# Expert rows added to the output by an accumulating scatter, in place of a result list that is gathered at the end

## The chip, the cores and the metric

The kernel runs on one core of a Trainium2 chip. The metric is the device time of one launch in microseconds (us), and lower is better. The engines are PE (TensorE), DVE (VectorE), ACT (ScalarE), POOL (GpSimd) and SP (SyncE, which here only issues DMAs).

## The reference

Four layers run one after the other over 6250 nodes of 256 features: a relational graph sum, a routed feed-forward block, a second graph layer and a mixture of eight experts. The change touches only the last.

```python
def _L1_ffn_ref(x, Wg, bg, bias, W1, b1, W2, b2):        # x: the layer norm of the third layer's result
    gate_logits = x_flat @ Wg + bg + bias
    topk_vals, topk_idx = jax.lax.top_k(gate_logits, TOP_K)          # 2 of 8 experts for each node
    topk_w = jax.nn.softmax(topk_vals, axis=-1)
    combine = (jax.nn.one_hot(topk_idx, NUM_EXPERTS, dtype=x.dtype) * topk_w[..., None]).sum(axis=1)
    h = jax.nn.relu(jnp.einsum('td,edh->teh', x_flat, W1) + b1)      # 256 -> 512
    y = jnp.einsum('teh,ehd->ted', h, W2) + b2                       # 512 -> 256
    out = jnp.einsum('ted,te->td', y, combine)
...
x = x + _L1_ffn_ref(...)
```

## The kernel before

The nodes are worked on in 49 blocks of 128. In the third layer's stage, which also makes the gates, `hand_over` gives every node two slots, one in the region of each of its two experts. POOL scatters the block's normed rows (tile `h`) to those slots of the DRAM tensor `sorted_d` with two indirect DMAs (`sort_rows`). So each expert's rows end up next to each other. What a node has before the experts' share (its third-layer result and the weighted second biases) goes to the DRAM tensor `first_d`.

After the last block DVE works out the list of tiles (`make_tiles`): 106 tiles of 128 sorted rows, each of one expert, with the expert's number and the first row of each tile in `tile_i`. POOL fills the end of each expert's last tile with pad rows by 8 more indirect DMAs (`L630`). Then comes the tile stage, a software pipeline over the tiles j with two of each buffer (q = j % 2):

- SP (`load_tile`, L510) loads tile j's 128 rows into `tok[q]`.
- PE does, for each j, three things in this order: `turn_tokens` turns tile j over (L1563), `tile_hidden` makes the hidden layer of tile j-1 (L1826, 16 matmul records), `tile_output` makes the result of tile j-2 (L1834, 8 records).
- ACT copies the turned rows (`tokens_turned`, L1515), applies the relu to tile j-1 (`tile_relu`, L1523) and issues the store of tile j-2's result (`store_result`, L1529).
- DVE takes tile j-2's result out of PSUM (`take_result`, L1363) and then copies tile j's expert weights out of the resident `arena` (`tile_weights`: first weights L1354, first bias L1355, second weights L1356). One semaphore, `r_w`, tells PE and ACT that all three are there.

The results go to the DRAM list `result_d`. SP also reads all of `first_d` into SBUF (`rows_acc`), by one DMA that it issues behind the first two tile loads. After the last store POOL gathers, for each of the 49 blocks, the two result rows of each node (L639, 98 indirect DMAs). DVE multiplies them by their gates and adds them to `rows_acc` (`add_rows`, L1384), and SP writes each block to `out`.

Every engine runs its own program in order, and waits are on semaphores. So what stands behind a waiting instruction on its engine waits too.

Of the kernel before, what the change touches and what calls it, by code (L numbers as in the profile page):

```python
# [54 lines left out]
REGION = NPAD + P  # L55
TILES = -(-(2 * NPAD + EXPERTS * (P - 1)) // P)
TILES += TILES % 2
SPARE_TILES = TILES - 2 * BLOCKS
TILE_STEPS = 12 + 3 * EXPERTS
# [4 lines left out]
def gnn_kernel(nc, x, edge_ints, dst_lanes, src_lanes, norm0, norm1_lanes, wrel, wr, br, w1, b1, w2, b2,  # L64
# [4 lines left out]
    sorted_d = nc.dram_tensor("sorted_d", (EXPERTS * REGION + SPARE_TILES * P, D), F32, kind="Internal").ap()  # L69
    result_d = nc.dram_tensor("result_d", (TILES * P, D), F32, kind="Internal").ap()  # L70
    first_d = nc.dram_tensor("first_d", (NPAD, D), F32, kind="Internal").ap()
# [4 lines left out]
    with ctx:  # L76
# [107 lines left out]
        h = sb("h", [P, D])  # L184
# [14 lines left out]
        slot_i = sb("slot_i", [P, 2], I32)  # L199
        slot_all = sb("slot_all", [P, 2, BLOCKS])  # L200
        gate_all = sb("gate_all", [P, 2, BLOCKS])
        ends = sb("ends", [P, 5, EXPERTS])
# [9 lines left out]
        row_all = w2f[:, D:D + 2 * BLOCKS].bitcast(I32).rearrange("p (a b) -> p a b", a=2)  # L212
# [21 lines left out]
        DEC_STEPS, R_STEPS = 7, 8  # L234
# [3 lines left out]
        def stage4(n):  # L238
# [5 lines left out]
        tok = [stage4(D) for _ in range(2)]  # L244
# [5 lines left out]
        pick = [stage4(2 * D).rearrange("p (a d) -> p a d", a=2) for _ in range(2)]  # L250
        rows_acc = accf[:, 0:BLOCKS * D].rearrange("p (b d) -> p b d", d=D)
# [6 lines left out]
        row_shift, row_sum = kf[:, 0:2, :], kf[:, 2:4, :]  # L258
# [61 lines left out]
        r_slot, r_out, r_first, r_back = sem("r_slots"), sem("r_sorted"), sem("r_first_out"), sem("r_first_back")  # L320
        r_step, r_tiles, r_spare = sem("r_step"), sem("r_tiles"), sem("r_spare_tiles")
        r_in = [sem(f"r_tokens_in{q}") for q in range(2)]
        r_tr, r_tT, r_w, r_hid, r_relu, r_y, r_res = (
            sem(f"r_{n}") for n in ("transposed", "tokensT", "weights", "hidden", "relu", "result", "taken"))
        r_st = [sem(f"r_result_out{q}") for q in range(2)]
        r_pick = [sem(f"r_picked{q}") for q in range(2)]
        r_rows = sem("r_result_rows")
        r_add, r_done = sem("r_added"), sem("r_rows_done")
# [60 lines left out]
        def _(sp):  # L389
# [110 lines left out]
            sp.dma_start(sorted_d[EXPERTS * REGION:, :], x[0:SPARE_TILES * P, :]).then_inc(r_spare, 16)  # L500
# [11 lines left out]
            sp.wait_ge(r_tiles, 2)  # L512
# [5 lines left out]
            sp.wait_ge(e_side, BLOCKS)  # L518
            sp.wait_ge(r_first, 16 * BLOCKS)
            sp.dma_start(rows_acc, first_d.rearrange("(b p) d -> p b d", p=P)).then_inc(r_back, 16)  # L520
# [6 lines left out]
            sp.wait_ge(r_done, 16 * BLOCKS)  # L527
# [3 lines left out]
        def _(pool):  # L531
# [95 lines left out]
            pool.wait_ge(r_tiles, 1)  # L627
            hold(pool)
            for e in range(EXPERTS):
                pool.indirect_dma_start(sorted_d, bass.IndirectOffsetOnAxis(ap=ends_i[:, e:e + 1], axis=0),  # L630
                                        h[:, :], None).then_inc(r_out, 16)
            pool.wait_ge(r_rows, 1)
            for q in range(2):
                pool.wait_ge(r_st[q], 16 * (TILES // 2))
            for b in range(BLOCKS):

                wait(pool, r_add, 2 * (b - 1))
                for n in range(2):
                    pool.indirect_dma_start(pick[b % 2][:, n, :], None, result_d,  # L639
                                            bass.IndirectOffsetOnAxis(ap=row_all[:, n, b:b + 1], axis=0)  # L640
                                            ).then_inc(r_pick[b % 2], 16)
# [3 lines left out]
        def _(dve):  # L645
# [61 lines left out]
            def norm_block(b, q, times):  # L707
# [11 lines left out]
                dve.tensor_scalar(h[:, :], xa[:, q, :], mv[:, 0, 0:1], rstd[:, 0:1],  # L719
# [202 lines left out]
            def node_norm(b):  # L922
                norm_apply(d0, b, z[:, 0:D], h[:, :])
                dve.wait_ge(d0["h"], b + 1)
                wait(dve, d0["out"], 16 * b)
                dve.tensor_tensor(base[:, :], z[:, 0:D], h[:, :], ALU.add).then_inc(d0["base"], 1)
# [182 lines left out]
            def node_work(b, e):  # L1109
# [29 lines left out]
                if e == 3:  # L1139
                    norm_apply(d1, b, x3, h[:, :])  # L1140
# [20 lines left out]
            G, M1, OH1, G2, M2, OH2, C1, C = (g8[:, j, :] for j in range(8))  # L1161
# [20 lines left out]
            def gates_b(b):  # L1182
# [7 lines left out]
                gate(b, 17, dve.scalar_tensor_tensor(out=C, in0=OH2, scalar=G2W, in1=C1, op0=ALU.mult,  # L1190
                                                     op1=ALU.add))

            def hand_over(b):
# [9 lines left out]
                dve.tensor_copy(gate_all[:, :, bass.ds(b, 1)], gs[:, 6:8].unsqueeze(2)).then_inc(r_step, 1)  # L1203
# [97 lines left out]
            def make_tiles():  # L1301
# [8 lines left out]
                size, whole, last, jump, none = (ends[:, n, :] for n in range(5))  # L1310
                at_tile, expert, row = iota_w[:, 0:TILES], tile_f[:, 0, :], tile_f[:, 1, :]
                dve.wait_ge(r_step, made[0])
                make(dve.tensor_tensor(size, place_next[:, :], region_at[:, :], ALU.subtract))
                make(dve.tensor_scalar(size, size, float(P - 1), None, ALU.add))
# [19 lines left out]
            def result_rows():  # L1334

                n = R_STEPS * BLOCKS + TILE_STEPS + 1
                jump = ends[:, 3, :]
                dve.tensor_copy(row_sum, slot_all[:, :, :]).then_inc(r_step, 1)
                dve.wait_ge(r_step, n)
                for e in range(EXPERTS - 1):  # L1340
                    dve.tensor_scalar(row_shift, slot_all[:, :, :], float((e + 1) * REGION),
                                      jump[:, e:e + 1], ALU.is_ge, ALU.mult).then_inc(r_step, 1)
                    dve.wait_ge(r_step, n + 2 * e + 1)
                    dve.tensor_tensor(row_sum, row_sum, row_shift, ALU.subtract).then_inc(r_step, 1)
                    dve.wait_ge(r_step, n + 2 * e + 2)
                dve.tensor_copy(row_all[:, :, :], row_sum).then_inc(r_rows, 1)
# [3 lines left out]
            def tile_weights(j, q):  # L1350

                e = tile_register(dve, expert_reg, 0, j, EXPERTS - 1)
                wait(dve, r_y, j - 1)
                dve.tensor_copy(wt1[q], ew1_sb[:, bass.ds(e, 1), :, :].rearrange("p e k n -> p (e k) n"))  # L1354
                dve.tensor_copy(bt1[q], eb1_sb[:, bass.ds(e * EC, EC)])  # L1355
                dve.tensor_copy(wt2[q], ew2_sb[:, bass.ds(e, 1), :, :].rearrange("p e c n -> p (e c) n")  # L1356
                                ).then_inc(r_w, 1)

            def take_result(j, q, times):

                dve.wait_ge(r_y, j + 1)
                wait(dve, r_st[q], 16 * times)
                dve.tensor_copy(res[q], ps_y2[q][:, 0:D]).then_inc(r_res, 1)  # L1363

            def all_results():
                tile_weights(0, 0)
                tile_weights(1, 1)
                result_rows()
                for q in range(2):
                    take_result(q, q, 0)  # L1370
                    tile_weights(2 + q, q)
                with dve.Fori(2, TILES // 2) as m:  # L1372
                    for q in range(2):
                        take_result(2 * m - 2 + q, q, m - 1)
                        tile_weights(2 * m + q, q)
                for q in range(2):
                    take_result(TILES - 2 + q, q, TILES // 2 - 1)

            def add_rows(b):

                dve.wait_ge(r_pick[b % 2], 32 * (b // 2 + 1))
                for n in range(2):
                    wait(dve, r_add, 2 * b + n)
                    dve.scalar_tensor_tensor(out=rows_acc[:, b, :], in0=pick[b % 2][:, n, :],  # L1384
                                             scalar=gate_all[:, n, b:b + 1], in1=rows_acc[:, b, :], op0=ALU.mult,
                                             op1=ALU.add).then_inc(r_add, 1)
# [10 lines left out]
            all_steps1(dve, step1)  # L1397
            make_tiles()
            dve.wait_ge(r_tiles, 2)
            dve.wait_ge(e_sum, NCH * BLOCKS)  # L1400
            all_results()
            dve.wait_ge(r_back, 16)
            for b in range(BLOCKS):
                add_rows(b)
# [3 lines left out]
        def _(act):  # L1408
# [77 lines left out]
            def step1(tile, node):  # L1486
# [6 lines left out]
                if node is not None:  # L1493
                    act.wait_ge(d1["o0"], node + 1)
                    act.dma_start(first_d[bass.ds(node * P, P), :], first_o).then_inc(r_first, 16)
# [21 lines left out]
            def tile_relu(j, q):  # L1517
                act.wait_ge(r_hid, j + 1)
                act.wait_ge(r_w, j + 1)
# [7 lines left out]
            def store_result(j, q):  # L1527
                act.wait_ge(r_res, j + 1)
                act.dma_start(result_d[bass.ds(j * P, P), :], res[q]).then_inc(r_st[q], 16)  # L1529

            def tile(j, q):
                tokens_turned(j, q)
                tile_relu(j - 1, 1 - q)
                store_result(j - 2, q)
# [6 lines left out]
            def last_tiles():  # L1541
                tile_relu(TILES - 1, 1)
                store_result(TILES - 2, 0)
                store_result(TILES - 1, 1)
# [388 lines left out]
```

## Time and profile before

| | |
|---|---|
| time of the kernel, median of 3 runs | 6474.94 us (6472.4 to 6475.5) |
| the profiled execution: its own time, and its span | 6475.97 us, 6473.8 us |
| mean granted TensorE clock (1 is full speed) | 0.911 |
| busy over the span | PE 5184.8 (80%), DVE 3641.8 (56%), POOL 1859.0 (29%), ACT 1114.7 (17%) |
| tile stage, first to last `take_result` | starts at 5614.28 and 6325.94 us |
| gathers of the result rows (L639) | start at 6328.96 to 6464.5 us |

A row of the timeline gives the start and the length in us, the engine, the line, the operation with its output and inputs, the number of merged instructions, and in brackets how long the engine sat idle before and what ended that. Starts count from the first instruction of the span.

### The profile page before, as it was taken

The page shows a single profiled execution, that of the slowest core. Times are in us where ns is not written, and L with a number is a line of the kernel's source. Part 1 is how long each engine was busy: PE and PEld are TensorE (multiplying, and loading weights), DVE is VectorE, ACT ScalarE, POOL GpSimd, SP SyncE. Part 2 cuts the span into 40 slices and gives each one's busy share as a digit, 9 for nine tenths or more (in the row PEclk, how much of TensorE's full clock was granted, in tenths as well). Part 3 has the DMA queues.
Part 4 walks back from the last instruction along what each step waited for, and adds up shares of the span by engine and source line. Part 5 has one row for each costly group of instructions (what it writes and reads, how often), then busy time and mean ns, then how long its engine had stood idle before and what let it go on. Part 6 is the DMA issues. An engine that isn't in the chain of part 4 may idle for free. (4 is left out here: it accounts for less than half of the span.)

```text
span 6473.8 us, 105551 instructions
## 1 busy us (share of the span) xinstructions
PE 5184.8 (80%) x35470; PEld 4505.0 (70%) x35470; DVE 3641.8 (56%) x10818; ACT 1114.7 (17%) x2350; POOL 1859.0 (29%) x1839
## 2 busy tenths in 40 slices
PE   6888868888888888888719999999999999577670
PEld 2333347787878787878619888888888888466660
DVE  3222246766666666666557777777777777322223
ACT  1111100111111111111102222222222222122220
POOL 0000027777777777777300000000000000000005
PEclk9999988999999999999859999999999999788885
DMA  3333333333333333333350000000000000211114
GB/s 146 124 130 131 124 134 105 102 100 101 101 102 100 101 100 102 100 102 100 83 168 14 13 16 15 13 16 15 13 16 15 13 16 15 68 39 39 39 36 122
DMA packets 259825, 468.20 MB, mean 72 GB/s; under 512 B 83592, under 2 KB 192016, under 8 KB 252976
## 3 DMA queue, kind: packets, MB, share of 16 engines
q0 software_dynamic: 87408, 238.80, 13.1%
q1 hardware_dynamic: 135936, 99.27, 5.3%
q10 hardware_dynamic: 36432, 129.52, 5.2%
q8 instruction: 26, 0.43, 0.0%
q14 instruction: 23, 0.19, 0.0%
HBM read 299.71 MB, written 163.71 MB: 72 GB/s over the span
## 5 line engine op out<-in xcount | busy, mean ns | idle before, releaser
L570 POOL DMA_INDIRECT ring<-table,idx x1617 | 1656.1, 1024 | 1445.5 <-DVE idx L775 966.3
L1786 PE MATMUL ps_y<-ring,acc 128*128 128x128 f32 x9604 | 1244.0, 284 | 156.6 <-ACT ring L1484 156.6
L1786 PEld LDWEIGHTS ps_y<-ring,acc 128*128 128x128 f32 x9604 | 1174.4, 199 | 175.4 <-ACT ring L1484 174.8
L1611 PE MATMUL ps_seg<-onehot,ring 128*128 128x64 f32 x6468 | 752.7, 277 | 43.5 <-DMA ring<-table,idx 43.5
L1611 PEld LDWEIGHTS ps_seg<-onehot,ring 128*128 128x128 f32 x6468 | 754.0, 195 | 47.8 <-DMA ring<-table,idx 44.9
L1770 PE MATMUL ps_seg<-ring 128*128 128x128 f32 x4998 | 687.3, 281 | 106.0 <-DVE ring L1237 106.0
L621 POOL DMA_INDIRECT sorted_d<-h,slot_i x98 | 95.1, 970 | 2312.7 <-DVE slot_i L1204 2255.4
L1770 PEld LDWEIGHTS ps_seg<-ring 128*128 128x128 f32 x4998 | 634.4, 197 | 108.9 <-issue 106.2
L1237 DVE TENSOR_SCALAR ring<-iota_w,pair,pair_w 128x128 f32<-128x128 f32 x2499 | 699.4, 342 | 0.0
L1234 DVE TENSOR_TENSOR ring<-iota_w,pair 128x512 f32<-128x512 f32 (+1 forms) x686 | 441.1, 643 | 315.4 <-PE ps_seg L1770 297.8
L1484 ACT ACTIVATE ring<-ps_seg 128x512 f32<-128x512 f32 (+1 forms) x686 | 372.1, 557 | 1095.8 <-PE ps_seg L1770 1095.8
L1578 PE MATMUL ps_seg<-arena,hT 128*128 128x512 f32 x1176 | 541.6, 612 | 0.0
L1650 PEld LDWEIGHTS ps_y<-arena 128*128 128x128 f32 x3528 | 414.6, 192 | 123.4 <-DVE arena L898 116.3
L1650 PE MATMUL ps_y<-arena 128*128 128x102 f32 x3528 | 432.6, 277 | 77.8 <-DVE arena L898 77.8
L1826 PE MATMUL ps_h<-ring 128*128 128x128 f32 x1696 | 292.1, 344 | 212.8 <-ACT ring L1515 105.7
L727 DVE COPY arena<-ps_seg 128x512 f32<-128x512 f32 x196 | 135.6, 692 | 533.6 <-PE ps_seg L1578 533.6
L1457 ACT ACT_TABLE_LOAD x96 | 123.2, 1283 | 1811.3 <-DVE mv L835 1811.3
L1826 PEld LDWEIGHTS ps_h<-ring 128*128 128x128 f32 x1696 | 269.7, 250 | 236.0 <-issue 119.3
L1578 PEld LDWEIGHTS ps_seg<-arena,hT 128*128 128x128 f32 x1176 | 228.5, 198 | 271.7 <-issue 271.7
L791 DVE TENSOR_SCALAR onehot<-iota_w,drel,ewt 128x64 f32<-128x64 f32 x1617 | 383.5, 332 | 14.5
L1363 DVE COPY ring<-ps_y 128x256 f32<-128x256 f32 x106 | 45.0, 425 | 536.9 <-PE ps_y L1834 536.9
L1563 PE MATMUL ps_t<-ident,h 128*128 128x128 f32 x294 | 70.7, 327 | 317.6 <-DVE h L846 172.5
(270 smaller groups left out, 5775.5 us busy)
## 6 DMA issues: line engine op xcount, KB each, us to landing
table<-arena ACTq DMA_DIRECT2D x49, 2048.0 KB, 6.6
ring<-table,idx POOLq DMA_INDIRECT x1617
ring<-sorted_d SPq DMA_DIRECT2D x106, 128.0 KB, 2.1
result_d<-ring ACTq DMA_DIRECT2D x106, 128.0 KB, 2.2
arena<-in_ew SPq DMA_DIRECT2D x2, 4096.0 KB, 19.5
xa<-in_x SPq DMA_DIRECT2D x49, 128.0 KB, 5.2
xb<-in_x SPq DMA_DIRECT2D x49, 128.0 KB, 2.8
base_d<-base ACTq DMA_DIRECT2D x49, 128.0 KB, 2.1
```

Source lines behind the costliest of these rows:

```text
L570: pool.indirect_dma_start(ring[:, s, t, :], None, table0, bass.IndirectOffsetOnAxis(ap=idx[:, s, t:t + 1], axis=0)).then_inc(l0["rows"][s] ...
L727: dve.tensor_copy(tbuf[q][:, c * CH:(c + 1) * CH], t_banks[c % 4][:, :]).then_inc(a_ev_v, 1)
L791: ins = dve.tensor_scalar(onehot[:, s, t, :], iota_w[:, 0:WIN], drel[:, s, t:t + 1], ewt[:, s, t:t + 1], ALU.is_equal, ALU.mult)
L1234: dve.tensor_tensor(side_dst[c % 2][:, 0:n, :], iota_w[:, :].unsqueeze(1).broadcast_to([P, n, P]), pair[:, 0, b0:b0 + n].unsqueeze(2).broa ...
L1237: ins = dve.tensor_scalar(side_src[c % 2][:, j, :], iota_w[:, :], pair[:, 1, b0 + j:b0 + j + 1], pair_w[:, b0 + j:b0 + j + 1], ALU.is_equa ...
L1484: act.activation(edge_sum[c % 2][:, 0:n * P], ps_edge[c % 2][:, 0:n * P], ACT.Copy).then_inc(e_out, 1)
L1578: ins = pe.matmul(t_banks[c % 4][:, :], hT[:, q, k * P:(k + 1) * P], wrel_sb[:, k, c * CH:(c + 1) * CH], start=(k == 0), stop=(k == KD - 1))
L1611: ins = pe.matmul(ps_sum[s][:, k * WIN:(k + 1) * WIN], ring[:, s, t, k * P:(k + 1) * P], onehot[:, s, t, :], start=(t == 0), stop=(t == TG ...
L1650: ins = pe.matmul(ps_tab[:, 0:2 * BUCKETS], at_rank[k % 2][:, t, :], fields[k % 2][:, t, :, :].rearrange("p a b -> p (a b)"), start=(k == ...
L1770: ins = pe.matmul(ps_edge[c % 2][:, j * P:(j + 1) * P], side_dst[c % 2][:, j, :], side_src[c % 2][:, j, :], start=True, stop=True)
L1786: ins = pe.matmul(ps_side[:, k * P:(k + 1) * P], rows, edge_sum[c % 2][:, j * P:(j + 1) * P], start=(b == 0 and k == 0), stop=(b == BUCKET ...
L1826: ins = pe.matmul(ps_h[q][:, c * P:(c + 1) * P], wt1[q][:, k, c * P:(c + 1) * P], tokT[q][:, k * P:(k + 1) * P], start=(k == 0), stop=(k = ...
```

## The change

Each tile now adds its rows to `out` itself. `first_d`, `result_d`, `rows_acc`, the gathers and `add_rows` are gone. The blocks' first parts are written straight to `out`. A sorted row grows from 256 to 265 elements: behind the 256 features stand the node's eight gates and its number. `make_tiles` has more to do, since the pad rows need nodes of their own, different ones within a tile (an adding scatter must not name a row of `out` twice), with gates of zero. In a tile, DVE multiplies the result by the gate as it takes it out of PSUM, and POOL adds the 128 rows to `out` by an indirect DMA with `compute_op=ALU.add`. The adds go one after the other: each waits for the one before it to land. The copy of the weights is cut in two: `first_weights` now waits for the relu two tiles back and stands ahead of `take_result`; `second_weights` stands behind it and behind a wait for that tile's add.

```diff
@@ SP
             def load_tile(j, q):
                 wait(sp, r_tr, j - 1)
+                wait(sp, r_w2, j - 1)
                 sp.dma_start(tok[q], sorted_d[bass.ds(at_row, P), :]).then_inc(r_in[q], 16)
...
-            sp.dma_start(rows_acc, first_d.rearrange("(b p) d -> p b d", p=P)).then_inc(r_back, 16)
...
-            for b in range(BLOCKS):
-                sp.wait_ge(r_add, 2 * (b + 1))
-                sp.dma_start(out[b * P:(b + 1) * P, :], rows_acc[:, b, :]).then_inc(r_done, 16)
@@ POOL
-            for b in range(BLOCKS):
-                wait(pool, r_add, 2 * (b - 1))
-                for n in range(2):
-                    pool.indirect_dma_start(pick[b % 2][:, n, :], None, result_d, ...
+            def add_result(j, q):
+                pool.wait_ge(r_res, j + 1)
+                wait(pool, r_add, 16 * j)
+                hold(pool)
+                pool.indirect_dma_start(out, bass.IndirectOffsetOnAxis(ap=node_t[q], axis=0), res[q], None,
+                                        compute_op=ALU.add).then_inc(r_add, 16)
@@ DVE
-            def tile_weights(j, q):
+            def first_weights(j, q):
                 e = tile_register(dve, expert_reg, 0, j, EXPERTS - 1)
-                wait(dve, r_y, j - 1)
+                wait(dve, r_relu, j - 1)
+                hold(dve)
                 dve.tensor_copy(wt1[q], ew1_sb[:, bass.ds(e, 1), :, :].rearrange("p e k n -> p (e k) n"))
-                dve.tensor_copy(bt1[q], eb1_sb[:, bass.ds(e * EC, EC)])
+                dve.tensor_copy(bt1[q], eb1_sb[:, bass.ds(e * EC, EC)]).then_inc(r_w1, 1)
+            def second_weights(j, q, times, e):
+                dve.wait_ge(r_in[q], 16 * (times + 1))
+                hold(dve)
+                dve.tensor_copy(gate_t[q], tok[q][:, bass.ds(GATES_AT + e, 1)])
+                dve.tensor_copy(node_t[q], tok[q][:, NODE_AT:ROW].bitcast(I32))
                 dve.tensor_copy(wt2[q], ew2_sb[:, bass.ds(e, 1), :, :].rearrange("p e c n -> p (e c) n")
-                                ).then_inc(r_w, 1)
+                                ).then_inc(r_w2, 1)
...
-            def take_result(j, q, times):
+            def take_result(j, q):
                 dve.wait_ge(r_y, j + 1)
-                wait(dve, r_st[q], 16 * times)
-                dve.tensor_copy(res[q], ps_y2[q][:, 0:D]).then_inc(r_res, 1)
+                wait(dve, r_add, 16 * (j - 1))
+                dve.tensor_scalar(res[q], ps_y2[q][:, 0:D], gate_t[q], None, ALU.mult).then_inc(r_res, 1)
...
+            def next_tile(j, q, times):
+                e = first_weights(j, q)
+                take_result(j - 2, q)
+                wait(dve, r_add, 16 * (j - 1))
+                second_weights(j, q, times, e)
...
+            dve.memset(pads, 0.0).then_inc(r_blank, 1)
             make_tiles()
-            dve.wait_ge(r_tiles, 2)
+            dve.wait_ge(r_tiles, 3)
             all_results()
@@ PE
             def tile_hidden(j, q):
-                pe.wait_ge(r_w, j + 1)
+                pe.wait_ge(r_w1, j + 1)
             def tile_output(j, q):
                 pe.wait_ge(r_relu, j + 1)
+                pe.wait_ge(r_w2, j + 1)
```

`make_tiles` gets some 25 lines: three operations over 128 x 784 elements, three over 128 x 384, a dozen over 128 x 8, and one matmul on PE (semaphore `r_lost`) in between. Only then may POOL scatter the pad rows. `result_rows`, which made the gathers' list on DVE, is gone.

DVE's rows of one tile of the loop, before (`ring` holds the tile buffers, `tile_i` the tile list):

```order
L334 ISA [waits r_result]
L1363 COPY ring<-ps_y 128x256 [waits r_result_out0]
L376 ISA
L376 TENSOR_LOAD tile_i
L1354 ISA [waits r_result]
L1354 COPY ring<-arena 128x1024
L1355 ISA
L1355 COPY ring<-eb_sb 128x4
L1356 ISA
L1356 COPY ring<-arena 128x1024
```

And of the change, the same place (`r_relu` is the relu's semaphore, `r_added_to_out` the adding scatter's, `r_tokens_in0` the tile load's):

```order
L1376 ISA [waits r_relu]
L1376 COPY ring<-arena 128x1024
L1377 ISA
L1377 COPY ring<-eb_sb 128x4
L335 ISA [waits r_result]
L1393 TENSOR_SCALAR ring<-ps_y,ring 128x256 [waits r_added_to_out]
L335 REGISTER_ALU
L1382 ISA [waits r_added_to_out]
L1384 ISA [waits r_tokens_in0]
L1384 COPY ring<-ring 128x1
L1385 COPY ring<-ring 128x1
...
L1386 COPY ring<-arena 128x1024
```

The first weights have moved ahead of the result, and between the result and the second weights there are now a wait for an add and one for a load.

POOL's rows behind the pad rows, of the change; before, the 98 gathers of L639 stood here, and none of them in the tile loop:

```order
L628 DMA sorted_d<-ring,ends_i 52224x265 x7
L636 DMA out_x<-ring 6272x256 [waits r_first_out,r_taken]
L636 DMA out_x<-ring 6272x256 [waits r_taken,r_added_to_out]
...
L335 REGISTER_ALU [waits r_taken]
L636 DMA out_x<-ring 6272x256 [waits r_added_to_out]
```

Each tile has one adding DMA, behind a wait for its result (`r_taken`) and for the add before it.

SP's rows of one tile load in the loop, of the change:

```order
L521 ISA
L377 TENSOR_LOAD tile_i
L378 ISA
L511 ISA [waits r_second_weights,r_transposed]
L511 DMA ring<-sorted_d 128x265
```

The load of tile j waited only for the turning over of tile j-2; now it also waits for DVE's second weights of tile j-2.

## Rows read from the trace of the kernel before

**Rows 1.** Windows: the tile stage and the rest (columns as named).
```profile
core 0: us, PE busy (x) PEld busy (x) DVE busy (x) ACT busy (x) POOL busy (x), PEclk, DMA share, GB/s
5614.00:6326.00 712.00, 499.14 (x2712) 446.27 (x2710) 186.66 (x418) 158.49 (x519) 0.00 (x0) 0.88 0.13 38
6326.00:6473.00 147.00, 0.00 (x0) 0.00 (x0) 47.89 (x99) 0.00 (x0) 93.83 (x98) 0.51 0.46 132
```

**Rows 2.** The chain that ended last, by line, in 5614 to 6326 us.
```profile
by line: PE ps_h L1826 40.0%; PE ps_y L1834 27.2%; issue 11.8%; DVE ring L1356 4.3%; DVE ring L1363 3.8%; ACTq L1529 3.0%; ACT ring L1515 2.9%; DVEq L376 2.1%; DVE ring L1355 1.2%; DVEq L1372 1.1%; DVE ring L1354 0.6%; DVEq L1354 0.4%; DVEq
```

**Rows 3.** Timeline of two tiles in the middle of the tile stage.
```profile
5942.79 0.42 DVE L1363 COPY ring<-ps_y 128x256 f32<-128x256 f32 x1 [5.79 <-PE ps_y L1834]
5943.43 0.70 DVE L1354 COPY ring<-arena 128x1024 f32 x1 [0.22 <-issue]
5944.04 0.16 DVE L1355 COPY ring<-eb_sb 128x4 f32 x1
5944.11 0.69 DVE L1356 COPY ring<-arena 128x1024 f32 x1
5944.90 2.02 PE L1826 MATMUL ps_h<-ring 128*128 128x128 f32 x16 [2.04 <-ACT ring L1515]
5946.76 1.89 PE L1834 MATMUL ps_y<-ring,hid 128*128 128x256 f32 x8
5948.49 0.38 PE L1563 MATMUL ps_t<-ident,ring 128*128 128x128 f32 x2
5948.69 0.42 DVE L1363 COPY ring<-ps_y 128x256 f32<-128x256 f32 x1 [3.89 <-PE ps_y L1834]
...
5950.94 3.68 PE L1826 MATMUL ps_h<-ring 128*128 128x128 f32 x16 [2.06 <-DVE ring L1356]
...
5956.48 0.42 DVE L1363 COPY ring<-ps_y 128x256 f32<-128x256 f32 x1 [5.78 <-PE ps_y L1834]
```

**Rows 4.** Timeline: first and last of the 106 `take_result`, first gather, last adds.
```profile
5614.28 0.42 DVE L1363 COPY ring<-ps_y 128x256 f32<-128x256 f32 x1 [34.12 <-PE ps_y L1834]
...
6325.94 0.42 DVE L1363 COPY ring<-ps_y 128x256 f32<-128x256 f32 x1 [1.30 <-PE ps_y L1834]
...
6328.96 0.99 POOL L639 DMA_INDIRECT ring<-result_d,w_sb  x1 [745.81 <-DMA result_d<-ring]
...
6467.23 1.00 DVE L1384 SCALAR_TENSOR_TENSOR acc<-ring,gate_all,acc 128x256 f32<-128x256 f32 x2 [1.18 <-DMA ring<-result_d,w_sb]
```

**Rows 5.** Timeline: from the tile list to the first tiles.
```profile
5572.73 1.45 POOL L630 DMA_INDIRECT sorted_d<-h,ends_i  x1 [9.08 <-DVE tile_i L1332]
...
5585.12 1.14 SPq L510 DMA_DIRECT2D ring<-sorted_d  x2
...
5588.54 3.71 PE L1826 MATMUL ps_h<-ring 128*128 128x128 f32 x16
...
5607.72 0.69 PE L1563 MATMUL ps_t<-ident,ring 128*128 128x128 f32 x2 [15.48 <-DMA ring<-sorted_d]
```

**Rows 6.** Timeline: two DVE operations, of 512 and of 98 elements.
```profile
5544.44 0.69 DVE L1127 TENSOR_TENSOR z<-ps_seg,gb_sb 128x512 f32<-128x512 f32 x1 [2.14 <-issue]
...
5575.55 0.27 DVE L1341 TENSOR_SCALAR kf<-slot_all,ends 128x98 f32<-128x98 f32 x1
```

**Rows 7.** Timeline: a block's slots are ready on DVE, and POOL's scatter.
```profile
5534.67 0.16 DVE L1204 CAST slot_i<-slot_f 128x2 int32<-128x2 f32 x1
...
5535.61 0.97 POOL L621 DMA_INDIRECT sorted_d<-h,slot_i  x1 [37.58 <-DVE slot_i L1204]
```

**Rows 8.** DMA issues (KB each, median us from issue to landing).
```profile
ring<-sorted_d SPq DMA_DIRECT2D x106, 128.0 KB, 2.1
...
acc<-first_d SPq DMA_DIRECT2D x1, 6272.0 KB, 21.0
out_x<-acc SPq DMA_DIRECT2D x49, 128.0 KB, 1.9
...
sorted_d<-h,slot_i POOLq DMA_INDIRECT x98, 2.5
ring<-result_d,w_sb POOLq DMA_INDIRECT x98, 2.8
```

More of the change, by code:

```diff
@@ L55 @@
 REGION = NPAD + P
+ROW = D + EXPERTS + 1
+GATES_AT, NODE_AT = D, D + EXPERTS
 TILES = -(-(2 * NPAD + EXPERTS * (P - 1)) // P)
@@ L242, in stage4 @@
             return ringf[:, at4[0] - n:at4[0]]
-        tok = [stage4(D) for _ in range(2)]
+        tok = [stage4(ROW) for _ in range(2)]
         tokT = [stage4(D) for _ in range(2)]
@@ L249, in gnn_kernel @@
         res = [stage4(D) for _ in range(2)]
-        pick = [stage4(2 * D).rearrange("p (a d) -> p a d", a=2) for _ in range(2)]
-        rows_acc = accf[:, 0:BLOCKS * D].rearrange("p (b d) -> p b d", d=D)
+        gate_t = [stage4(1) for _ in range(2)]
+        node_t = [stage4(1).bitcast(I32) for _ in range(2)]
+        pads = stage4((EXPERTS + 1) * ROW).rearrange("p (e c) -> p e c", c=ROW)
+        in_last = wt2[1].rearrange("p c n -> p (c n)")[:, 0:EXPERTS * 2 * BLOCKS].rearrange(
+            "p (e n) -> p e n", e=EXPERTS)
+        below_end = wt1[1].rearrange("p c n -> p (c n)")[:, 0:EXPERTS * 2 * BLOCKS].rearrange(
+            "p (e n) -> p e n", e=EXPERTS)
         picked = sb("picked", [P, 3, BUCKETS], I32)
@@ L318, in gnn_kernel @@
                "trH", "hT", "lg", "gate", "exp", "ct", "cts", "b2", "o0")}
-        r_slot, r_out, r_first, r_back = sem("r_slots"), sem("r_sorted"), sem("r_first_out"), sem("r_first_back")
+        r_slot, r_out, r_first = sem("r_slots"), sem("r_sorted"), sem("r_first_out")
         r_step, r_tiles, r_spare = sem("r_step"), sem("r_tiles"), sem("r_spare_tiles")
         r_in = [sem(f"r_tokens_in{q}") for q in range(2)]
[L323 to L328, printed above, removed]
+        r_tr, r_tT, r_w1, r_w2, r_hid, r_relu, r_y, r_res = (
+            sem(f"r_{n}") for n in ("transposed", "tokensT", "first_weights", "second_weights", "hidden", "relu",
+                                    "result", "taken"))
+        r_add, r_blank, r_lost = sem("r_added_to_out"), sem("r_blank_rows"), sem("r_lost_lanes")
         block = ctx.enter_context(nc.Block())
@@ L1159, in gate @@
                 dve.wait_ge(d1["gate"], GATE_STEPS * b + n)
-            G, M1, OH1, G2, M2, OH2, C1, C = (g8[:, j, :] for j in range(8))
+            G, M1, OH1, G2, M2, OH2, C1 = (g8[:, j, :] for j in range(7))
             V0, R1, V1, R2, DL, DEN, G1, G2W = (gs[:, j:j + 1] for j in range(8))
@@ L1308, in make @@
                     dve.wait_ge(r_step, made[0])
-                size, whole, last, jump, none = (ends[:, n, :] for n in range(5))
+                size, whole, last, jump, none, full, free, taken, node, lost, last_row = (
+                    ends[:, n, :] for n in range(11))
                 at_tile, expert, row = iota_w[:, 0:TILES], tile_f[:, 0, :], tile_f[:, 1, :]
@@ L1332, in make_tiles @@
                 dve.tensor_copy(tile_i[:, :, :], tile_f[:, 0:2, :]).then_inc(r_tiles, 1)
[L1334 to L1346, printed above, removed]
+                every = [P, EXPERTS, 2 * BLOCKS]
@@ new lines, in make_tiles @@
+                slots = slot_all[:, :, :].rearrange("p a b -> p (a b)").unsqueeze(1).broadcast_to(every)
+                blocks = BLOCKS - 1
+                make(dve.scalar_tensor_tensor(out=last_row, in0=full, scalar=float(P), in1=region_at[:, :],
+                                              op0=ALU.mult, op1=ALU.add))
+                make(dve.tensor_tensor(in_last, slots, last_row.unsqueeze(2).broadcast_to(every), ALU.is_ge))
+                make(dve.tensor_tensor(below_end, slots, place_next[:, :].unsqueeze(2).broadcast_to(every), ALU.is_lt))
@@ new lines, in make_tiles @@
+                make(dve.tensor_reduce(free, in_last[:, :, 0:blocks], AX_X, ALU.min))
+                make(dve.tensor_scalar(lost, free, float(BLOCKS), None, ALU.is_gt))
+                make(dve.tensor_scalar(free, free, float(BLOCKS), None, ALU.min))
+                made[0] += 1
+                dve.tensor_scalar(node, free, float(P), kf[:, 7, 0:1], ALU.mult, ALU.add).then_inc(r_step, 1)
+                dve.wait_ge(r_step, made[0])
+                dve.wait_ge(r_lost, 1)
+                make(dve.scalar_tensor_tensor(out=taken, in0=ps_m[:, 16:16 + EXPERTS], scalar=float(N), in1=node,
+                                              op0=ALU.add, op1=ALU.subtract))
@@ L1365, in all_results @@
             def all_results():
-                tile_weights(0, 0)
-                tile_weights(1, 1)
-                result_rows()
                 for q in range(2):
-                    take_result(q, q, 0)
-                    tile_weights(2 + q, q)
+                    second_weights(q, q, 0, first_weights(q, q))
+                for j in range(2, 4):
+                    next_tile(j, j % 2, 1)
                 with dve.Fori(2, TILES // 2) as m:
                     for q in range(2):
-                        take_result(2 * m - 2 + q, q, m - 1)
-                        tile_weights(2 * m + q, q)
+                        next_tile(2 * m + q, q, m)
@@ L1376, in all_results @@
                 for q in range(2):
[L1377 to L1386, printed above, removed]
+                    take_result(TILES - 2 + q, q)
@@ L1883, in _ @@
             pe.wait_ge(r_slot, BLOCKS)
+            pe.wait_ge(r_step, R_STEPS * BLOCKS + TILE_STEPS + PAD_STEPS)
+            pe.matmul(ps_m[:, 16:16 + EXPERTS], before[:, :], ends[:, 9, :], start=True, stop=True).then_inc(r_lost, 1)
+            pe.wait_ge(r_tiles, 3)
             all_results()
```

86 lines of the change are left out of this document (44 added, 42 removed).

## The prediction

> **What bounds the kernel now.** I read the windows first. The tile stage takes 712 us, and PE is busy for 499 of them at a granted clock of 0.88. Behind it lie 147 us in which PE does nothing at all, and POOL gathers and DVE adds [rows 1]. The change touches these two stretches and the short one ahead of them, so I cost each by itself.
>
> In the tile stage the chain runs mostly through PE (hidden layer 40.0%, output 27.2%), yet 11.8% of it is "issue", and most of the rest is DVE and ACT [rows 2]. So PE has gaps, and the chain passes through other engines there. The timeline shows the circuit. `take_result` starts at 5942.79. The three weight copies follow it, up to 5944.80, while the hidden layer of the next tile starts only at 5944.90, after PE has idled 2.04 us. The next `take_result` starts at 5948.69: 5.90 us for this tile. The following one takes to 5956.48, 7.79 us, because its hidden layer needs 3.68 us in place of 2.02 for the same 16 records [rows 3]. That is the lower of TensorE's two clock levels for part of the time, in one tile of two. Over all tiles, from the first `take_result` at 5614.28 to the last at 6325.94 [rows 4], it is 711.66 / 105 = 6.78 us a tile. Call this period C.
>
> The profiled time is 6475.97, 2.2 over its span, and 1.0 above the median.
>
> **The end: what goes.** From the last `take_result` (6325.94) to the end of the span (6473.8) there are 147.9 us [rows 4]. In the change there follow only the operation itself (0.42), POOL's start, the add, and the end of the program. POOL's start: a block's slots are ready at 5534.83 and the scatter starts at 5535.61, with the same wait and the same empty instruction ahead of it, so 0.78 [rows 7]. The end of the program: the last add on DVE ends at 6468.23, its store lands 1.9 later [rows 8], and the span ends 3.7 after that. Call L the time from POOL's start on an adding scatter to its landing: the new end is 0.42 + 0.78 + L + 3.7 = 4.9 + L.
>
> **The beginning: what is added, and a stall that goes.** Ahead of the tile loop DVE clears 9 x 265 = 2385 elements and does three operations over 784, three over 384, a dozen of 8 and a matmul's round trip. From the operations of 98 and 512 elements (0.27 and 0.69) an element costs 1.0 ns [rows 6]: 2.6 + 2.9 + 1.7, then 2.4 for the dozen (0.16 each as in [rows 7], with its wait 0.2), and 0.9 for the round trip as an estimate. That is 10.5 us. Nothing covers them: POOL's pad rows wait for them (before, their first scatter started at 5572.73), and the first tile load waits for the pad rows (5585.12) [rows 5]. The spare tiles' rows, now written by SP after the same wait, are covered by POOL's eight scatters.
>
> On the other hand PE waited 15.48 us for the third tile, until 5607.72 [rows 5]. The load of `rows_acc` (6272 KB, 21.0 us to landing [rows 8]) was issued ahead of it, and that load is gone. Before, the first hidden layer ended at 5588.54 + 3.71 = 5592.25, and `take_result` came 5614.28 - 5607.72 = 6.56 after the stall. Now: 5592.25 + 10.5 + 6.56 = 5609.3, which is 5.0 earlier.
>
> **The loop: a wait goes, and a longer one comes.** ACT no longer waits for DVE before it turns the next tile's rows, and the first weights are ready before PE wants them. So the 2.04 us gap of PE has no cause any more. But two new circuits are closed by the add.
>
> The first lies on DVE. Behind `take_result` DVE waits for the add of the same tile, and the second weights, the next tile's first weights and the next `take_result` are queued behind that wait. Once around: register load and first weights 0.22 + 0.61, bias 0.16, `take_result` 0.42, POOL's start 0.78, L, an address again 0.22, two small copies at 0.07 each, second weights 0.69 [rows 3, 7]. This gives C = 3.24 + L.
>
> The second goes through SP. The load of a tile waits for the second weights two tiles back. Then: issue 0.2 (an estimate, like the register gap), landing 2.1 [rows 8], turning over 0.4, hidden layer and output 3.8 (5944.90 to 5948.69), then from `take_result` on as above 2.25 + L [rows 3, 7]. It closes after two tiles: 2C = 8.75 + L at the full clock. If one of two tiles has a slow hidden layer as now, 1.66 more: 2C = 10.4 + L.
>
> So everything hangs on L, and no row shows an adding DMA. The nearest rows: a plain scatter of 128 rows of 1 KB lands after 2.5, a gather after 2.8, each with some 0.96 of POOL's own work in it [rows 7, 8]. An add reads the old rows, adds, and writes. Its lower bound is the plain scatter, 2.5. Its upper bound is a gather and a scatter one after the other, 5.3. Nothing here excludes either. I take 3.4: the scatter, plus about half of what a gather takes behind POOL's work (1.85). It lies nearer to the scatter, because the descriptors are made once and the landing is reported once.
>
> On the data itself a rule bears. By two loads (128 KB in 2.1, 6272 KB in 21.0) 128 KB more cost 0.39 us [rows 8], so an add whose only extra is a second read of as many bytes would have L = 2.9, C = 6.65 and a time of 6318. That is what the Trainium skill says in Collectives: The Full Stack, The bandwidth ceiling: a reducing DMA is slower not for the addition but because it "needs **two source reads**". No row here shows it. My 3.4 gives 6339 by the sum below.
>
> With L = 3.4 the first circuit gives C = 6.64, the second 6.1 at full clock and 6.9 with one slow tile of two. I take 6.85, since the clock now alternates this way and PE's busy share per tile hardly changes. Then the loop gains nothing: 105 x (6.85 - 6.78) = +7.
>
> Sum: time = 5609.3 + 105 C + 4.9 + L + 2.2 = 5616.4 + 105 C + L. With 6.85 and 3.4: 6339, and 6338 for the median.
>
> **Rivals.**
>
> *The add is slow (slower).* With L = 5.3 DVE's circuit gives C = 8.54, and the time is 6518. The end's 143 us would then have been moved into the loop, some 1.7 a tile. It decides from L = 4.9 on, where 106 L = 6476 - 5616.4 - 105 x 3.24. For it: the adds can't overlap, each waits for the one before, and DVE stands still meanwhile. Against it: it needs the read to cost all that a whole second DMA costs.
>
> *The add is nearly a plain scatter.* With L = 2.5 and the clock at its upper level C is 5.74 and the time 6222; with one slow tile of two C is 6.46 and the time 6297.
>
> *TensorE falls to its lower clock more often.* PE works some 4.3 of 6.85 us a tile and stands still for the rest. Now a hidden layer of 3.68 shows in one tile of two [rows 3]. If every tile had it, and the output grew alike (1.89 x 0.82 = 1.55), then 2C = 8.75 + 1.66 + 1.55 + 3.4 = 15.4, C = 7.68 and the time 6426. The rule beside it is in the Trainium skill, TensorE: Matmul & The Clock Gate, HAM oscillation: a PE that waits for a DMA between short bursts falls back and starts each burst cold. The trace agrees in part, with a clock of 0.88 [rows 1].
>
> **How the numbers follow.** Chances: the forecast (L from 2.9 to 4.0, 6300 to 6385) 0.50; nearly a plain scatter (below 6300) 0.17; colder clock or L up to 4.8 (6385 to 6460) 0.15; within 13 us (0.2%, about what a measurement of this kernel can tell from no change) 0.03; slow add 0.15. So faster 0.82, same 0.03, slower 0.15. The range 6250 to 6460 leaves out the slow add, the case of no change, and the best end of the cheap add. The forecast's own range is 6300 to 6385.
>
> **What the profile of the change would show.** The gathers are gone, and the span ends some 8 us after the last `take_result`. The first `take_result` starts near 5609. POOL has 106 adding scatters in the tile stage, landing after 3.4. DVE's longest waits in the loop are for the add, and for PE's output. `take_result` comes every 6.85 us. The forecast is wrong if L is above 4.9, if POOL's work for an add is much over 0.97, or if PE waits for the tile load with L small.

## The result, and the profile after

The changed kernel takes 6392.32 us (median of 4 runs, 6386.78 to 6393.2), against 6473.67 us (6469.92 to 6475.5) for the kernel before. The ratio is 0.9873, with a 95% interval from 0.9856 to 0.989: faster by 1.3%. That is on the side that was forecast, and 54 us above its number. It lies within the wide range (6250 to 6460), but 7 us above the forecast's own (6300 to 6385), in the stretch to which the prediction gave 0.15 for a colder clock or a slower add. The profiled execution took 6386.78 us, the lowest of the four. Its span is 6384.7.

The page's list of the costliest groups has two new lines that answer to the gathers and adds of before (busy time, mean ns of one, then the idle time before them and its releaser):

```profile
L636 POOL DMA_INDIRECT out_x<-ring x106 | 164.7, 1554 | 625.2 <-DVE ring L1393 587.2
L1384 DVE COPY ring<-ring 128x1 f32 x106 | 16.3, 154 | 522.7 <-DMA out_x<-ring 508.5
```

The first is the adding scatter: POOL itself works 1.55 us on each, where a plain scatter took 0.97 [rows 7]. The second is the copy of the gate, the first instruction behind DVE's wait for the add: over the kernel, DVE stands there for 508.5 us.

The windows view of the tile stage (the columns as in [rows 1]) and the timeline's first and last `take_result` (L1393) with the last add:

```profile
5625.00:6370.00 745.00, 497.68 (x2624) 437.08 (x2624) 204.71 (x601) 154.02 (x504) 156.32 (x101) 0.84 0.22 36
```

```profile
5601.19 0.48 DVE L1393 TENSOR_SCALAR ring<-ps_y,ring 128x256 f32<-128x256 f32 x1 [1.57 <-PE ps_y L1850]
...
6372.91 0.48 DVE L1393 TENSOR_SCALAR ring<-ps_y,ring 128x256 f32<-128x256 f32 x1 [1.72 <-PE ps_y L1850]
...
6376.35 1.55 POOL L636 DMA_INDIRECT out_x<-ring  x1 [2.75 <-DMA out_x<-ring]
```

A tile takes (6372.91 - 5601.19) / 105 = 7.35 us, against 6.78 before. PE is busy for 0.67 of the stage, 0.70 before, at a clock of 0.84 in place of 0.88. The end after the last `take_result` fell from 147.9 us to 6384.7 - 6372.91 = 11.8. So 136 us went from the end and 13 from the beginning (5614.28 to 5601.19), and 105 x 0.57 = 60 came back in the loop: 89 in all, which is 6475.97 - 6386.78.

Why a tile takes 7.35 us is read from the chain of work over two rounds of two tiles, in order of time (start, length, what):

```profile
5957.74 0.50 DVE ring L1393
...
5959.08 3.76 DMA out_x<-ring
...
5963.13 0.12 DVE ring L1384
5963.24 0.10 DVE ring L1385
5963.34 0.65 DVE ring L1386
...
5964.24 2.10 DMA ring<-sorted_d
...
5966.47 0.68 PE ps_t L1578 x2
5967.15 2.90 PE ps_h L1841 x16
5970.05 1.75 PE ps_y L1850 x8
...
5971.92 0.08 DVE ring L1377
5972.00 0.48 DVE ring L1393
...
5973.32 3.71 DMA out_x<-ring
...
5978.44 1.99 DMA ring<-sorted_d
...
5980.56 0.68 PE ps_t L1578 x2
5981.24 3.41 PE ps_h L1841 x16
5984.65 2.68 PE ps_y L1850 x8
```

Here it goes through the prediction's second circuit, piece by piece: the result, the add, the second weights, a tile's load, and PE, which turns that tile over and only then makes the hidden layer and the output of the two tiles ahead of it. From one L1393 to the one two tiles later it takes 14.26 us, the next time 15.47 (to 5987.47), on average over the stage 14.7. The pieces that differ most between the two rounds are PE's: 4.65 and 6.09 for hidden layer and output, which take 3.8 at the full clock.

The first circuit, DVE's own, is nearly as long. In the first round above, the result was taken as DVE ended the next tile's bias copy (L1377), 0.2 us after PE's output, so both circuits closed nearly together. Over the kernel `take_result` waited for PE in 29 tiles of 106, and before in all of them (536.9 us in total):

```profile
L1393 DVE TENSOR_SCALAR ring<-ps_y,ring x106: 475/479/486, 5601.2 to 6372.9; 128x256 f32<-128x256 f32 x106
...
  PE ps_y L1850: 25.1, 29
```

By DVE's timeline, a tile whose `take_result` did not wait for PE came 7.11 us after the one before it, and one that did 8.01. So the 7.35 are some 7.1 of DVE's own circuit and some 0.2 of waiting for PE.

The view of the adds by their line gives L:

```profile
L636 POOL DMA_INDIRECT out_x<-ring x106: 1553/1553/1623, 5602.4 to 6376.3; - x106
...
DMA to landing us min/median/max: 3.5/3.8/4.2
```

### The profile page after: what moved, and what is told of

It reads as the page before. It is cut to its first block and busy times, and to the rows that moved or that the text cites. A ratio compares the mean times of both kernels' runs of the same rounds, so it can differ in the third digit from the quotient of the medians.

```text
span 6384.7 us, 106266 instructions
## 1 busy us (share of the span) xinstructions
PE 5192.0 (81%) x35472; PEld 4504.8 (71%) x35472; DVE 3620.8 (57%) x10935; ACT 1114.7 (17%) x2350; POOL 1931.2 (30%) x1847
## 5 line engine op out<-in xcount | busy, mean ns | idle before, releaser
L636 POOL DMA_INDIRECT out_x<-ring x106 | 164.7, 1554 | 625.2 <-DVE ring L1393 587.2
L1384 DVE COPY ring<-ring 128x1 f32 x106 | 16.3, 154 | 522.7 <-DMA out_x<-ring 508.5
L1578 PEld LDWEIGHTS ps_t<-ident,h 128*128 128x128 f32 x294 | 35.2, 157 | 365.1 <-DVE h L849 181.2
```

The costliest lines, as they stand in the source:

```text
L636: pool.indirect_dma_start(out, bass.IndirectOffsetOnAxis(ap=node_t[q], axis=0), res[q], None, compute_op=ALU.add).then_inc(r_add, 16)
```

## The experiments

What was open: which of the two circuits holds the loop, how much of it is the add and how much the wait for it, and what the split of the weights gives by itself. All runs were timed in three rounds beside the kernel before, whose median was 6474.64 in the first four and 6475.33 in the last four. The period is (last - first `take_result`) / 105 and the clock that of the window 5650 to 5990 us.

| kernel | median us | ratio to before, 95% | period | clock |
|---|---|---|---|---|
| the change | 6392.32 | 0.9873 (0.9856 to 0.989) | 7.35 | 0.83 |
| e1_no_add_wait | 6157.24 | 0.9511 (0.9495 to 0.9526) | 5.08 | 0.97 |
| e2_plain_scatter | 6297.47 | 0.9725 (0.9709 to 0.9741) | 6.44 | 0.87 |
| e3_weights_in_shadow | 6393.16 | 0.9876 (0.9859 to 0.9892) | 7.30 | 0.85 |
| e4_weights_behind_add | 7008.77 | 1.082 (1.0802 to 1.0838) | 13.2 | 0.65 |
| e5_split_alone | 6151.34 | 0.95 (0.9484 to 0.9516) | 3.71 | 1.00 |
| e6_no_add_wait_plain | 6058.66 | 0.9356 (0.934 to 0.9372) | 4.17 | 1.00 |
| e8_own_load_shadow | 6297.12 | 0.9723 (0.9707 to 0.9739) | 6.47 | 0.89 |
| e9_own_load_no_wait | 6104.94 | 0.9425 (0.941 to 0.9441) | 4.63 | 1.00 |

**e1: DVE no longer waits for a tile's own add.** The wait protects only the node numbers, which the scatter still reads. They get a buffer of their own until the result is taken.

```diff
-                dve.tensor_copy(node_t[q], tok[q][:, NODE_AT:ROW].bitcast(I32))
+                dve.tensor_copy(node_a[q], tok[q][:, NODE_AT:ROW].bitcast(I32))
@@ take_result
                 wait(dve, r_add, 16 * (j - 1))
+                dve.tensor_copy(node_t[q], node_a[q])
@@ next_tile
-                wait(dve, r_add, 16 * (j - 1))
+                wait(dve, r_res, j - 1)
```

> A tile's node numbers are kept in a buffer of DVE's own until take_result copies them out, so the second weights no longer wait for the add of two tiles back; nothing else is changed. If DVE's wait for its own tile's add sets the period of the tile loop (7.35 us in the changed kernel), the period falls to what is left: PE's 4.4 us a tile, or add behind add (3.8 to landing and 0.5 to the next start, 4.3). That is 4.4 to 5.3 us and a time of 6080 to 6180. Rival: the adds in series set the period already, and DVE only shows it: no change, 6392.

It took 235 us less than the change. Neither circuit holds the loop now, and the chain of this kernel's tile stage, by line, is now the adds themselves:

```profile
by line: DMA out_x<-ring 82.1%; issue 12.0%; DVE ring L1395 3.1%; DVE ring L1394 1.2%; PE ps_y L1852 0.8%; POOLq L643 0.8%; PE ps_h L1843 0.8%; DMA ring<-sorted_d 0.6%; POOLq L336 0.3%; POOLq L340 0.2%; DVE ring L1387 0.1%; PE ps_seg L1580 
```

In POOL's timeline the adds follow each other at 5.1 and 5.3 us, every other one waiting for the one before it:

```profile
5865.30 1.76 POOL L637 DMA_INDIRECT out_x<-ring  x1 [3.56 <-DMA out_x<-ring]
5870.36 1.57 POOL L637 DMA_INDIRECT out_x<-ring  x1 [3.30 <-DVE ring L1395]
5875.62 1.75 POOL L637 DMA_INDIRECT out_x<-ring  x1 [3.69 <-DMA out_x<-ring]
```

Here an add also lands later, after 4.4 us in the median (3.6 to 4.8).

**e2: the same scatter without the adding.** This measures what the adding itself costs.

```diff
-                pool.indirect_dma_start(out, bass.IndirectOffsetOnAxis(ap=node_t[q], axis=0), res[q], None,
-                                        compute_op=ALU.add).then_inc(r_add, 16)
+                pool.indirect_dma_start(out, bass.IndirectOffsetOnAxis(ap=node_t[q], axis=0), res[q], None
+                                        ).then_inc(r_add, 16)
```

> The same scatter without the addition, so the rows of out hold one writer's values and the sums are left out. Landing should fall from 3.8 to 2.5 us and POOL's work from 1.55 to 0.97. If the add's duration stands whole in DVE's circuit, the period falls by 1.3 and the time by 137, to 6255. If the circuit through SP's tile load sets the period, which closes over two tiles, it falls by half of that: 6324. If PE and its clock set it: 6392.

95 us less, between the two theories' times. The view by line shows the scatter with nothing else changed:

```profile
L636 POOL DMA_INDIRECT out_x<-ring x106: 967/969/979, 5608.0 to 6285.3; - x106
...
DMA to landing us min/median/max: 2.4/2.4/2.6
```

So the adding costs 3.8 - 2.4 = 1.4 us: 0.58 of it in POOL's own work, and 0.8 behind. The period fell by 0.91, less than 1.4 and more than half of it. The first circuit has L once a tile, the second once in two. So this fits a near tie of the two, though part of it can be the clock (0.87 in place of 0.83).

**e3: the first weights between the result and the wait.** This takes 0.7 us from DVE's circuit, and leaves SP's as it is.

```diff
-                e = first_weights(j, q)
                 take_result(j - 2, q)
+                e = first_weights(j, q)
                 wait(dve, r_add, 16 * (j - 1))
```

> The next tile's first weights and bias are copied behind take_result, while the add is under way, instead of ahead of take_result. If DVE's circuit sets the period, 0.7 to 0.95 us (two copies, and the loop's branch that now stands at take_result) leave it: 6290 to 6320. If the circuit through SP's tile load sets it, the copies were never in it: 6392. With both near each other, as the sum says (6.9 against 6.5 at full clock and 7.3 with one slow hidden layer of two), something between, 6320 to 6380.

No change: 6393.16. DVE's rows show how the gain is lost, as every other tile is now shorter and the one behind it longer:

```profile
5862.80 0.48 DVE L1393 TENSOR_SCALAR ring<-ps_y,ring 128x256 f32<-128x256 f32 x1
5870.95 0.48 DVE L1393 TENSOR_SCALAR ring<-ps_y,ring 128x256 f32<-128x256 f32 x1 [1.81 <-PE ps_y L1850]
5876.97 0.48 DVE L1393 TENSOR_SCALAR ring<-ps_y,ring 128x256 f32<-128x256 f32 x1
5884.87 0.48 DVE L1393 TENSOR_SCALAR ring<-ps_y,ring 128x256 f32<-128x256 f32 x1 [1.67 <-PE ps_y L1850]
```

8.15, 6.02, 7.90: a pair takes what it took, and the second tile of it waits for PE. DVE's wait for PE at `take_result` grew from 25.1 us to 123.4 in all. So with DVE's circuit shortened, the circuit of two tiles through SP holds the pair by itself, at the same length.

**e4: both weights behind the wait.** This is the adding half of the change with the weights in one piece, as they were before, and so nearly without the split.

```diff
-                e = first_weights(j, q)
                 take_result(j - 2, q)
                 wait(dve, r_add, 16 * (j - 1))
+                e = first_weights(j, q)
```

> First weights behind the wait for the add, together with the second ones, which is the order before the split with the add's wait in it. The next hidden layer then starts only after the add: take_result 0.5, start 0.85, add 3.9, branch and copies 1.1, hidden layer 2.0, output 1.9 make 10.2 a tile at full clock, so 6690 or more. Rival: the place of the first weights is worth nothing, because PE waits for its tile load anyway: 6392 to 6430.

Slower by 8.2% than before. The timeline shows a straight line from one add to the next, and TensorE at its lower level:

```profile
5864.56 1.55 POOL L636 DMA_INDIRECT out_x<-ring  x1 [12.04 <-DVE ring L1393]
5869.03 0.70 DVE L1376 COPY ring<-arena 128x1024 f32 x1 [5.32 <-DMA out_x<-ring]
...
5870.05 3.78 PE L1841 MATMUL ps_h<-ring 128*128 128x128 f32 x16 [6.75 <-DVE ring L1377]
...
5873.62 3.16 PE L1850 MATMUL ps_y<-ring,hid 128*128 128x256 f32 x8
```

PE waits some 6.7 us, and then its hidden layer and output take 6.94. The same records take 3.84 in e5 below. This difference of 3.1 is about what the period of 13.2 lies above the 10.2 that was worked out with the full clock.

**e5: the split alone.** The kernel before, with its list and gathers; only the copy of the weights is cut in two, with the first half ahead of `take_result`.

```diff
+            def first_weights(j, q):
+                e = tile_register(dve, expert_reg, 0, j, EXPERTS - 1)
+                wait(dve, r_relu, j - 1)
...
+                e = first_weights(j, q)
                 take_result(j - 2, q, times - 1)
-                tile_weights(j, q)
+                second_weights(j, q, e)
@@ PE, tile_hidden and tile_output
-                pe.wait_ge(r_w, j + 1)
+                pe.wait_ge(r_w1, j + 1)
...
+                pe.wait_ge(r_w2, j + 1)
```

> The kernel before with the second half of the change alone: the first weights are copied ahead of take_result, with a semaphore of their own; the result list and the gathers stay. If PE's 2.0 us gap of each tile came from the weights, the period falls from 6.78 to PE's own work, 4.4 to 5.0 us, and the time to 6290 or less (6225). Rival: PE's clock or the tile loads hold the loop of before, and the split is worth at most half a microsecond a tile: 6420 or more.

It came out 74 us below what was expected, and is 241 us faster than the whole change. The windows view shows why:

```profile
5650.00:5990.00 340.00, 340.00 (x2369) 316.72 (x2368) 159.25 (x364) 139.18 (x457) 0.00 (x0) 1.00 0.23 70
```

PE has no gap left, and its clock stays at the upper level in this window. The timeline of the same stretch has every hidden layer at 1.95 us, where before one of two took 3.68 [rows 3]:

```profile
5860.05 1.95 PE L1835 MATMUL ps_h<-ring 128*128 128x128 f32 x16
...
5861.84 1.89 PE L1844 MATMUL ps_y<-ring,hid 128*128 128x256 f32 x8
...
5863.79 1.95 PE L1835 MATMUL ps_h<-ring 128*128 128x128 f32 x16
```

**e6: e1 with the plain scatter of e2.**

> The kernel without DVE's wait (6157, period 5.08), with a plain scatter in place of the add; the sums are left out. If add behind add sets its period (4.3 to landing and 0.75 to the next start make 5.1), a landing after 2.4 takes that below PE's 4.4, and the time falls to about 6100. If PE, the tile loads or DVE set it already: 6157.

99 us below e1. So with no wait on DVE the adding still costs 0.91 of 5.08 us a tile. The plain scatter lands after 3.0 us here (median), not after the 2.4 of e2.

**e8: e3, and the gates and node numbers loaded by a small DMA of their own.** The tile's features then wait for PE only, as before the change, and SP's circuit is cut.

```diff
                 wait(sp, r_tr, j - 1)
+                sp.dma_start(tok[q][:, 0:D], sorted_d[bass.ds(at_row, P), 0:D]).then_inc(r_in[q], 16)
                 wait(sp, r_w2, j - 1)
-                sp.dma_start(tok[q], sorted_d[bass.ds(at_row, P), :]).then_inc(r_in[q], 16)
+                sp.dma_start(gn[q], sorted_d[bass.ds(at_row, P), GATES_AT:ROW]).then_inc(r_gn[q], 16)
```

> First weights in the add's shadow once more (6393 by itself, no change), and besides the gates and node numbers are loaded by a small DMA of their own, so the tile load waits only for the turning over, as before the change. If two circuits tie, DVE's through its add and SP's through the tile load, then with both shortened the period falls to the 6.1 us that the short tiles of the first run show, and the time to 6260. Rival: PE's lower clock holds the pair of tiles at 14.7 us whatever waits ahead of it: 6390.

96 us less than e3, so the load's wait was what held e3. It stayed 37 above what was expected. In its waits from 5650 to 6250 us (us in total, times, longest) PE no longer waits for the load. Half of its hidden layers wait for the last of the first weights (L1380), and for the other half the view names no releaser:

```profile
PE ps_h L1844 <- issue: 91.6, 45, 2.5
PE ps_h L1844 <- DVE ring L1380: 82.8, 46, 2.7
DVE ring L1396 <- PE ps_y L1853: 29.9, 34, 1.1
```

The last row is what is missing: `take_result` still waits for PE's output, 0.32 us a tile on average, or 34 us over the loop. Without it the period of 6.47 would be about the 6.1 that was expected. That PE is late because of the first weights and a clock of 0.89 is argued, not tried.

**e9: e1, and the load of e8.** The two edits together, in the change's own order of the weights.

> No wait of DVE for the add, and the gates and node numbers by a DMA of their own. If add behind add sets the period without the wait, the tile load's circuit does not matter there: 6157 as without the own load. If the tile load still holds PE there, the time falls to 6100 to 6130.

It is the fastest kernel here but for e6, which leaves the sums out: 287 us below the change and 370 below before. Its waits, of the window 5650 to 5990:

```profile
ACT hid L1550 <- PE ps_h L1846: 169.1, 73, 3.8
DVE ring L1397 <- DMA out_x<-ring: 140.8, 73, 2.4
POOL out_x L640 <- DMA out_x<-ring: 109.9, 37, 3.1
```

PE is busy for 292.8 of these 340 us. DVE and POOL still stand behind the adds, which come one after the other at 4.6 us, the landing of 3.9 (median) included. In e5, PE alone needs 3.71. e9 lies 52 us under e1, the time of the second theory, but not by its mechanism. PE did wait for loads in e1, but the adds are the chain in both kernels (82.1% in e1, 83.0% here, between the first and last `take_result`). The period fell by 0.45 us as their landing fell by 0.5, from 4.4 to 3.9. Why an add lands sooner beside the own load was not tried.

## Why the prediction was right, and where it was off

Its mechanism held: the end goes, and two circuits closed by the add take the place of PE's wait for the weights. Its sum set against the trace of the profiled execution, which is 5.5 us below the median:

| term | predicted | measured | difference |
|---|---|---|---|
| first `take_result` | 5609.3 | 5601.19 | -8.1 |
| loop, 105 tiles | 6.85 each | 7.35 each | +52.5 |
| last `take_result` to the end of the span | 8.3 | 11.8 | +3.5 |
| around the span | 2.2 | 2.1 | -0.1 |
| sum | 6339 | 6386.8 | +47.8 |

**The loop** is the step that was mis-sized. The tile of 6.85 was the second circuit, 2C = 10.4 + L, rounded down from 6.9. On the trace 2C is 14.7 with L at 3.8, so the rest is 10.9. Three parts of the 52 us follow: L, 0.4 over two tiles, 105 x 0.2 = 21; the rest, 0.5 over two tiles, 26; the rounding, 5. Hidden layer and output are not to blame: 5.46 were allowed on this path, with one slow hidden layer, and the two rounds above have 4.65 and 6.09, 5.37 on average. What is longer are many small pieces. In the two rounds they are the turning over (0.68 in place of 0.4), the gap from PE's output to `take_result` (0.17 on average in place of none; in the first round it is the end of DVE's own circuit), the weights and the issue of the load (1.40 in place of 1.25), and 0.2 more for the result, POOL's start and the load. The 0.68 could have been read from the row of before in which PE turns a tile over after a long wait: 0.69 [rows 5]. I had taken the 0.38 of a PE in mid-work [rows 3].

The colder clock was a rival with 6426, from a slow hidden layer and output in every tile. The clock did fall to 0.84, but the sum above shows that the allowance of one in two was enough. So the time lies in the band of that rival and of a slower add, but the clock is not the reason.

**L** was 3.8, not 3.4, well inside its bounds of 2.5 and 5.3. The slow add (5.3) and the nearly plain scatter (2.5) both fell. That POOL's own work on an add would be much over 0.97 had been named as a sign against the forecast; it was 1.55. It is POOL's work that was missed: 3.4 was the plain scatter's 2.5 and 0.9 behind POOL's work, with POOL's 0.97 unchanged. Of the 1.4 us that the adding costs, 0.58 is POOL's and 0.8 stands behind it. The Trainium skill (Collectives: The Full Stack, The bandwidth ceiling) puts a ReduceScatter's slowness, at large sizes, down to two source reads and not to the addition. With a second read as the whole extra, the prediction's rule gave L = 2.9. For this small scatter the trace does not bear that out: the 0.8 alone is twice the 0.39 of a further 128 KB.

**The two circuits.** The prediction held that they lie close together, and took the second as the longer by 0.2. By the measured L the first gives 3.24 + 3.8 = 7.04, against 7.11 in the tiles in which DVE did not wait for PE. The period is 7.35, and 7.30 in e3, where only the second is left to hold it. So they nearly tie: e3 shows that shortening the first alone gives nothing, e8 that shortening both does. The prediction had put PE's output among DVE's longest waits; it is 25.1 us, against 508.5 for the adds.

**The beginning.** The 10.5 us of added work on DVE were 9.6: the first load starts 33.5 us behind the clearing of the pads (5556.70 to 5590.17), where before it was 23.8 behind the start of `make_tiles`. From that load to the first `take_result` it took 11.0 instead of 13.7. The last 4.6 lie in the stage ahead, which ended that much earlier, and they are luck. The clearing of the pads starts at 5556.70 here, and at 5562.31 to 5562.53 in e2, e3 and e4, whose programs are the same up to there and whose first `take_result` comes at 5606.5 to 5607.0.

**The end.** The last add started 3.44 behind the last `take_result`, not 1.2. It waited 2.75 for the add before it, as the timeline's last row shows. The prediction had left that wait out.

**What the prediction did not see** is how large the two opposite effects in the loop were. It said that the loop gains nothing, and took 6.78 against 6.85 for a small difference. By e5 the split takes 105 x (6.78 - 3.71) = 322 us from the loop, and the add puts 105 x (7.35 - 3.71) = 382 back. Undone one after the other, that is 238 for DVE's wait for its own add (e1, 7.35 to 5.08), 47 for the load's wait behind it (e9, to 4.63), and 97 for what is left of the adding half (to 3.71), in which the adds in series are the chain. Another order would share it out otherwise, as e8 shows. Half of the change by itself is therefore better than all of it. The other half nearly by itself (e4) costs 534 us.

Left open: whether an add could be shorter with fewer or longer rows, why it lands sooner in e9 than in e1, and what makes PE late in e8.

## What to carry to other kernels

Price each half of a change by itself, even where the sum comes out near zero: a gain of 322 us and a loss of 382 looked like no effect. A wait on an engine that runs in order should guard as little as possible: here 512 bytes of node numbers held up two copies of 512 KB, the next load and PE's clock, and a second buffer for them was worth 235 us. When a circuit contains PE, work out its length at the clock that PE will have with the circuit's own waits, not at the clock it has now.

## What the runs showed of the hardware

- An adding indirect DMA of 128 rows of 1 KB lands 3.8 us after POOL starts on it, a plain one 2.4. POOL itself works 1.55 us on the first and 0.97 on the second (the change and e2). In e1 and e6, where DVE copies weights meanwhile, the medians of the landing were 4.4 and 3.0.
- POOL's work on an adding DMA went with what DVE did meanwhile. It was 1.55 us beside an idle DVE (the change), 1.57 with one of DVE's weight copies wholly beside it (e1, at 5870.36), and 1.75 with two of them back to back (e1, at 5865.30 and 5875.62). The Trainium skill (SBUF — State Buffer, SBUF: two separate sides) has the two engines share a pair of ports that one instruction holds alone. The rows agree in part. In e1, POOL worked for 1.63 to 1.97 us on 57 of the 106 adds. On 55 of these its work ended 0.07 to 0.10 us after such a copy did, as if held until then, and on none of the 49 shorter ones. But 202 of the 207 copies kept their 0.7 us, although POOL had mostly started first. No run here moved the copies to tell this cause from another.
- With no gap in PE's work (e5, 5650 to 5990 us) the granted clock was 1.00, the upper level, and a hidden layer took 1.95 us. It was 1.00 too in e9, where PE was busy for 292.8 of these 340 us. With gaps of some 6.7 us a tile (e4) it was 0.65, and a hidden layer took 3.78, though the work of a tile is the same.
